# Sums by source: edges sorted by source on the chip, and a gather in place of accumulating writes

**Profiler page.** The page is one execution under the profiler, slowest core; times in us unless marked ns, Lnnn a source line. Parts: engine busy times, 40 slices in busy tenths (PEclk is TensorE's granted clock), DMA queues, the critical chain, the costliest instruction groups (busy, mean ns, idle before and its releaser), DMA issues.

```text
span 7070.1 us, 63169 instructions
## 1 busy us (share of the span) xinstructions
PE 4469.4 (63%) x16498; PEld 3305.6 (47%) x16498; DVE 2887.4 (41%) x8058; ACT 799.5 (11%) x1766; POOL 5051.4 (71%) x4804
## 2 busy tenths in 40 slices
PE   4766779766666665555567555557555554555557
PEld 3555668545444454334446334446444443344336
DVE  8754325655555555321113211114111115555555
ACT  0000002322222223000000000000000000000002
POOL 6777750688888883777775777775777776777774
PEclk9988889888888887777778777778777777867779
DMA  3343443466666666333333333334333336666661
GB/s 104 112 117 116 140 122 110 59 71 71 71 71 72 71 71 170 109 104 105 105 105 118 104 104 105 104 105 123 105 104 105 105 104 185 207 206 205 203 204 48
DMA packets 502148, 817.08 MB, mean 116 GB/s; under 512 B 95860, under 2 KB 372080, under 8 KB 501808
## 3 DMA queue, kind: packets, MB, share of 16 engines
q0 software_dynamic: 300288, 615.29, 38.4%
q1 hardware_dynamic: 201520, 197.71, 8.8%
HBM read 658.77 MB, written 153.86 MB: 115 GB/s over the span
## 4 chain that ended last, share of the span: by engine, by line
POOL 63%; issue 23%; PE 8%; DVE 3%; DMA 2%; SPq 0%; ACT 0%; DVEq 0%; POOLq 0%; ACTq 0%
POOL ring L527 50%; POOL sums_by_src L549 13%; PE high L593 2%; PE acc L680 2%; PE acc L588 2%; PE acc L593 1%; DMA sums_by_src<-ring,E 1%; DVE H L1133 1%; PE high L588 1%; DVE X L1285 0%; PE high L579 0%; DVE onehot L1250 0%; DMA ring<-sums_by_src 0%; PE acc L579 0%; DVE H L1358 0%
## 5 line engine op out<-in xcount | busy, mean ns | idle before, releaser
L680 PE MATMUL acc<-ring,onehot 128*128 x8320 | 2818.7, 498 | 1963.8 <-DVE onehot L1250 1934.3
L680 PEld LDWEIGHTS acc<-ring,onehot 128*128 128x128 f32 x8320 | 1959.5, 246 | 2786.1 <-issue 2446.0
L527 POOL DMA_INDIRECT ring<-table_g,idx_dst x2346 | 2240.9, 955 | 893.5 <-issue 714.1
L1250 DVE TENSOR_TENSOR onehot<-iota_row,dl_dst 128x512 f32<-128x512 f32 x1040 | 717.0, 690 | 2830.1 <-SPq L300 2342.7
L549 POOL DMA_INDIRECT sums_by_src<-ring,E x782 | 1209.4, 1547 | 502.1 <-ACT high L1044 263.1
L527 POOL DMA_INDIRECT ring<-table_x,idx_dst x782 | 765.7, 979 | 269.2 <-issue 267.7
L527 POOL DMA_INDIRECT ring<-in_x_dram,idx_dst x782 | 759.7, 971 | 257.3 <-issue 252.8
L866 PE MATMUL high<-H,ring 128*128 x1664 | 549.7, 488 | 451.3 <-ACT high L1044 434.2
L866 PEld LDWEIGHTS high<-H,ring 128*128 128x128 f32 x1664 | 377.1, 237 | 547.9 <-issue 486.7
L1557 DVE TENSOR_SCALAR ring<-acc,E 128x128 f32<-128x128 f32 x832 | 283.8, 402 | 574.1 <-PE acc L597 574.1
L1261 DVE TENSOR_TENSOR ring<-ring,E 128x256 f32<-128x256 f32 x782 | 280.8, 421 | 421.2 <-DMA ring<-table_x,idx_dst 421.2
(11 more groups left out here) (275 smaller groups left out, 2911.6 us busy)
## 6 DMA issues: line engine op xcount, KB each, us to landing
E<-in_edge_attr_dram SPq DMA_DIRECT2D x781, 128.0 KB, 2.9
ring<-table_g,idx_dst POOLq DMA_INDIRECT x2346, 2.8
ring<-sums_by_src SPq DMA_DIRECT2D x36, 512.0 KB, 5.0
table_g<-H SPq DMA_DIRECT2D x36, 512.0 KB, 5.6
sums_by_src<-ring SPq DMA_DIRECT2D x2, 6272.0 KB, 38.5
ring<-in_x_dram,idx_dst POOLq DMA_INDIRECT x782, 2.8
sums_by_src<-ring,E POOLq DMA_INDIRECT x782, 3.8
ring<-table_x,idx_dst POOLq DMA_INDIRECT x782, 3.3
```

The lines of the kernel that those rows point to most:

```text
L527: pool.indirect_dma_start(out=ring_v[:, b % SLOTS, 0:D], out_offset=None, in_=table[name][:, :], in_offset=bass.IndirectOffsetOnAxis(ap=id ...
L680: pe.matmul(acc4[:, ds(to, width)], onehot[:, (q * BATCH + j) % ONEHOTS, :], ring[:, ds(slot, width)], start=False, stop=True, skip_group_ ...
L1250: last = tt(onehot[:, s:s + BATCH, :], iota_row[:, :].unsqueeze(1).to_broadcast((P, BATCH, P)), dl_ap[which][:, q * BATCH:(q + 1) * BATCH] ...
```

**Old kernel.**

| | us |
|---|---|
| median of the runs | 7086.5 |
| span of the profiled execution | 7070.1 |
| what lies around the span (median less span) | 16.4 |
| TensorE busy | 4469.4 (63%) |
| VectorE busy | 2887.4 (41%) |
| ScalarE busy | 799.5 (11%) |
| GpSimd busy | 5051.4 (71%) |

**Task.**

```python
def segment_sum(rows, seg): return jax.ops.segment_sum(rows, seg, 6250)

# layer 0
h = bn(x @ w1.T + b1)
agg = segment_sum(h[src], dst)
h = gelu(agg @ wr.T + br + h @ wroot.T)
x = layernorm(x + bn(h @ w2.T + b2) + x)
# layer 1: rows of the destination, weighted by the edge, summed by source
y = x @ W
x = layernorm(x + segment_sum(y[dst] * edge_weight[:, None], src) + b)
# layer 2: three times, with a gelu after the first two
g = segment_sum((g @ W)[src] * norm[:, None], dst) + b
# layer 3
x2 = segment_sum(relu(x[src] + edge_attr), dst)
```

**Modification.** The accumulating writes, the three tables sums_by_src, `rows_of_edges`, `late_tables` and VectorE's, TensorE's and ScalarE's loops of the source pass are gone. In their place:

- Beside the first gather VectorE sorts the edges by source. Each edge's source (13 bits) and destination (13 bits) are packed into one float key in nat(0), an array of 128 x 896 in H; its weight is carried along in a second array. A bitonic network of 17 merges sorts 784 x 128 keys. `sort_steps` lists its steps and `plan` places them in the groups q of pairs of the first gather, a budget of SORT_ROOM per group; they lie in q = 1 to 147. A "both" step is one round over all keys: minimum of the two halves, comparison into PSUM (bank 5), copy of the low weights, maximum, and two predicated copies that swap weights where the comparison says so, 448 columns each (392 where the stride lies across rows). For strides across partitions TensorE turns keys or weights by seven transposes into PSUM, and VectorE copies them back (40 such turns); "flip" steps change signs so that all comparisons go one way.
- Then, at q = 148 to 159, `source_tables` makes for the order by source what exists for the order by destination: indices, pairs, one-hot columns and weights. x_duos (the second use of x in the first gather) moves from q = 148 and on to q = 172 and on, and the first pass over x from q = 40 to q = 12 (Y0).
- y is stored as a fifth table in DRAM, and the source pass becomes a pass like the others, with `gather(1)`, `sum_pairs(1)` and `sum_tiles(1)`, that sums into X seeded with the own row and the bias. Its one-hots carry the weight of the edge and are made one by one (four operations of 128 columns).
- The product for g0, `gcn_product(0, ...)`, and the row statistics (`closed_stats`) run beside the end of that pass; layer norm, scaling and stores of g0 come behind it as before.
- SBUF has been repacked for this (names such as by_tile and small), and turned_0 has two buffers for turned rows where the removed code had four.

```diff
+        def sort_steps():
+
+            out = [("flip", -1, 0)]
+            for m in LEVELS:
+                if m >= 7:
+                    out += [("keys_in", m, 0), ("keys", m, m), ("weights_in", m, 0), ("weights", m, m)]
+                    out += [("both", m, b) for b in range(m - 1, 6, -1)]
+                    out += [("keys_back", m, 0), ("keys", m, 6), ("weights_back", m, 0), ("weights", m, 6)]
+                out += [("both", m, b) for b in range(min(m, 5 if m >= 7 else 6), -1, -1)]
+                if m + 1 < len(LEVELS):
+                    out += [("flip", m, 0)]
+            return out
+
...
+        step_q, turn_q = {}, {}
+
+        def plan():
+            q, room = 1, SORT_ROOM
+            for i in range(len(STEPS)):
+                if i in turns:
+                    before = [turn_q[turns[turns.index(i) - 1]]] if turns.index(i) else []
+                    taken = [step_q[turns[turns.index(i) - 1]]] if turns.index(i) else []
+                    at = max([step_q[made_by(i)] + 1] + [t + 1 for t in before + taken])
+                    turn_q[i] = at
+                    if at > q:
+                        room = min(room, 0) + SORT_ROOM
+                        q = at
+                while room <= 0:
+                    q, room = q + 1, room + SORT_ROOM
+                step_q[i] = q
+                room -= sort_cost(i)
+            return q
+
+        SORTED_AT = plan()
+        TB = SORTED_AT + 1
+        X_AT = TB + 24
+
...
+            for g in range(GS):
+                sp.wait_ge(sm("y_rows"), min(T, 4 * g + 4))
+                store_tiles("y", H, g)
...
-            for g in range(-(-T // GT)):
-                t0, t1 = g * GT, min(T, (g + 1) * GT)
-                if g >= 2:
-                    sp.wait_ge(sm("sum_kept"), g - 1)
-                for j in range(SUMS):
-                    load(part[:, g % 2, j, 0:(t1 - t0) * D],
-                         sums[j][0:NP, :].rearrange("(p t) d -> p (t d)", t=T)[:, t0 * D:t1 * D], sm(f"sums_in{g % 2}"))
...
-            pool.wait_ge(sm("rows_known"), 2)
-            pool.wait_ge(sm("sums_in0"), 16 * SUMS)
-            for g in range(GB):
-                pool.wait_ge(sm("rows_out"), g + 3)
-                for b in range(g * BATCH, min(B, (g + 1) * BATCH)):
-                    j = b % SUMS
-                    if b >= SUMS:
-                        pool.wait_ge(sm(f"added{j}"), 16 * (b // SUMS))
-                    pool.indirect_dma_start(
-                        out=sums[j][:, :], out_offset=bass.IndirectOffsetOnAxis(ap=to_b[:, b:b + 1], axis=0),
-                        in_=rows[:, b % (4 * BATCH), :], in_offset=None, compute_op=ALU.add).then_inc(sm(f"added{j}"), 16)
-
-            for n, name in ((2, "g0"), (3, "g1"), (4, "g2")):
+            pool.wait_ge(sm("idx_src_ready"), 1)
+            for n, name in ((1, "y"), (2, "g0"), (3, "g1"), (4, "g2")):
                 pool.wait_ge(*written(name))
...
+                for j in range(KT):
+                    n = P if j < KT - 1 else C - (KT - 1) * P
+                    to = bank[6 + j // 4]
+                    if way == "in":
+                        last = pe.transpose(to[:, j % 4 * P:j % 4 * P + n], source[0:n, j * P:(j + 1) * P], ident[0:n, 0:n])
+                    else:
+                        last = pe.transpose(to[0:n, j % 4 * P:(j % 4 + 1) * P], source[:, j * P:j * P + n], ident[:, :])
...
+                if n == 1:
+                    for j in range(BATCH):
+                        p = q * BATCH + j
+                        last = ts(onehot[:, s + j, :], iota_row[:, :], dl["src"][:, p:p + 1], w_q[:, p:p + 1],
+                                  ALU.is_equal, ALU.mult)
+                else:
+                    last = tt(onehot[:, s:s + BATCH, :], iota_row[:, :].unsqueeze(1).to_broadcast((P, BATCH, P)),
+                              dl_ap[which][:, q * BATCH:(q + 1) * BATCH].unsqueeze(2).to_broadcast((P, BATCH, P)), ALU.is_equal)
...
+            def compare_keys(i, b):
+                regions, _ = pairs_of(keys2[keys_at[i]], b)
+                for at, lo, hi in places_of(regions):
+                    last = tt(mask_of(lo, at), lo, hi, ALU.is_gt)
+                mark(last, "mask")
...
+                for (lo, hi), (to_lo, to_hi) in zip(regions, outs):
+                    tt(to_lo, lo, hi, ALU.min)
...
+                    last = tt(to_hi, lo, hi, ALU.max)
...
+            def keep_low_weights(b):
+                regions, _ = pairs_of(wts, b)
+                for at, lo, hi in places_of(regions):
+                    last = copy(shaped(half_tmp, lo, at), lo)
+                mark(last, "tmp")
+
+            def swap_weights(i, b):
+                regions, _ = pairs_of(wts, b)
+                for at, lo, hi in places_of(regions):
+                    last = nc.vector.copy_predicated(lo, mask_of(lo, at), hi)
+                mark(last, "weights")
+                wait_for("weights")
+                for at, lo, hi in places_of(regions):
+                    last = nc.vector.copy_predicated(hi, mask_of(lo, at), shaped(half_tmp, lo, at))
...
+                elif kind == "both":
+                    wait_for("keys")
+                    low_keys(i, b)
+                    wait_for("weights")
+                    compare_keys(i, b)
+                    keep_low_weights(b)
+                    high_keys(i, b)
+                    wait_for("mask", "tmp")
+                    swap_weights(i, b)
...
                 one_hots(0, q)
-                rows_of_edges(q)
-                late_tables(q)
                 first_pass(q)
                 first_weights(q)
+                key_source(q)
+                for i in steps_at(q):
+                    sort_step(i)
+                source_tables(q)
...
-            for i in range(QB + 2):
-                if i < QB:
-                    if i >= 2:
-                        dve.wait_ge(sm("spread"), i - 1)
-                    for j in range(BATCH):
-                        p = i * BATCH + j
-                        last = ts(diag[:, p % ONEHOTS, :], ident[:, :], src_q[:, p:p + 1], ones[:, 0:1], ALU.mult, ALU.mult)
-                    last.then_inc(sm("diag"), 1)
-                if 1 <= i <= QB:
-                    k = i - 1
-                    if k >= 2:
-                        dve.wait_ge(sm("c_mm"), k - 1)
-                    for j in range(BATCH):
-                        p = k * BATCH + j
-                        ts(onehot[:, p % ONEHOTS, :], iota_row[:, :], dl["dst"][:, p:p + 1], ones[:, 0:1], ALU.is_equal, ALU.mult)
-                    dve.wait_ge(sm("spread"), k + 1)
-                    for j in range(BATCH):
-                        p = k * BATCH + j
-                        last = ts(eqw[:, p % ONEHOTS, :], bank[k % 2][:, j * P:(j + 1) * P], src_q[:, p:p + 1], w_q[:, p:p + 1],
-                                  ALU.is_equal, ALU.mult)
-                    last.then_inc(sm("eqw"), 1)
-                if i >= 2:
-                    k = i - 2
-                    dve.wait_ge(sm("c_mm"), k + 1)
-                    if k >= 2:
-                        dve.wait_ge(sm("o_mm"), (k - 1) * BATCH + 1)
-                    s = k % 2 * BATCH
-                    copy(cT[:, s:s + BATCH, :].rearrange("p s j -> p (s j)"), bank[2 + k % 2]).then_inc(sm("cT"), 1)
...
+                if l == 0:
+                    if d == 0:
+                        dve.wait_ge(*written("y"))
+                    n = len(duo(d)) * D
+                    last = copy(H[:, 2 * d * D:2 * d * D + n], bank[6 + d % 2][:, 0:n])
...
+            for q in range(QB):
+                own_rows(1, q)
+                one_hots(1, q)
+                if q == 6:
+                    dve.wait_ge(sm("w1_sums"), 1)
+                    for h in range(DH):
+                        last = stt(wt["a"][:, h, :], bank[6][:, 0:D], -1.0 / D, wt["a"][:, h, :], ALU.mult, ALU.add)
+                    last.then_inc(sm("w1_centred"), 1)
+                closed_stats(1, q - 1)
+                next_table(0, q)
+            last = closed_stats(1, QB - 1)
+            next_table(0, QB)
+            next_table(0, QB + 1)
+            link(last)
+            layer_norm(3 + NZ)
+            link(tt(ln_w[:, 0, :], rstd[:, :], dis[:, :], ALU.mult))
+            dve.sem_inc(sm("v_scale"), 1)
+            dve.wait_ge(sm("gcn_rows"), ND)
+            for d in range(0, ND, 2):
+                for t in duo(d):
+                    last = ts(tile(H, t), tile(H, t), ln_w[:, 0, t:t + 1], None, ALU.mult)
+                last.then_inc(sm("g0_even"), 1)
+
+            for l in range(1, 3):
```

734 lines of the change are left out of this document (413 added, 321 removed).

**After the run.** New time over old: 0.940, so faster.

The changed kernel takes **6663.9 us** (median of four runs, 6656.7 to 6667.2) against 7087.1 us before: a ratio of 0.940, with a 95% interval from 0.9387 to 0.9413. Forecast were 6624 us and a range from 6555 to 6760. The sign and the size held; 40 us of the forecast gain of 463 did not come. The profiled execution has a span of 6660.5 us, 409.6 less than the one of before.

| part | before, us | after, us | difference | forecast |
|---|---|---|---|---|
| first gather, first to last start | 1000.3 | 1076.3 | +76.0 | +50 |
| convolution and products, to y's last row | 246.7 | 249.2 | +2.5 | 0 |
| source pass, to the first gather of g0 | 1566.6 | 1066.2 | -500.4 | -513 |
| g0, g1, g2, with their turns | 3032.6 | 3036.6 | +4.0 | 0 |
| turn to x3, x3, last part | 1203.6 | 1211.9 | +8.3 | 0 |

A forecast was written before the change was run, and what follows sets the result against it. GpSimd's rate of making indirect DMAs was taken to bound the kernel. Span 7070.1 - 513 (source pass) + 50 (sort beside the first gather) = 6607, plus 16.4 around the span: 6624 us, range 6555 to 6760.

The forecast's parts named there:

- What bounds the kernel: Whole kernel: GpSimd's rate of making indirect DMAs is the length of five of six passes; source pass bound by dearer accumulating writes.
- The source pass: Pass by source, 1566.6 us, replaced by store 3.1, gathers 984.5 and tail 66: 1053.6 us, gain 513 (485 to 520).
- they hide under the 4.7 us: New source pass: VectorE's four weighted one-hots per group hide under the 4.7 us that four gathers take.
- The tail: End of the new source pass: 36.8 plus 5 us, layer norm, scaling and stores; sum 66 us (60 to 85).
- The sort: Beside the first gather: 541 us of sort on VectorE, group 147 ending at 859 us; last gather at 1071, +50 us.
- the bounds given for GpSimd's own pace beside a busy VectorE: First gather, if VectorE kept up: gathers of 1.33 or 1.43 us each, end at 1046 or 1099, +25 or +78 us.
- Behind the sort: First gather after 859 us: GpSimd runs at its own 1.26 us, 42 x 4 gathers, 212 us.
- What lies around the span: Whole run: 16.4 us between the trace's span of 7070.1 and the median of 7086.5, kept for the changed kernel.
- The passes said to be unchanged: Passes g0, g1, g2 and x3: unchanged, 0 us.
- Hidden: Rival, first gather: GpSimd, not VectorE, sets the pace; -17 to +25 us, total 6557 to 6599 us; chance 0.15.
- Dearer rounds: Rival, sort: predicated copy at two passes, or 0.5 us more per group; total 6698 to 6764 us; chance 0.20.
- Blocked descriptors: Rival, first gather: every gather waits for one whole VectorE operation of 0.55 us; +290, 6864 us; chance 0.04.

The follow-up runs named there:

- the expectation above: Written for the changed kernel with crosswise copies and one predicated copy where partners stand 1 or 2 columns apart (57 rounds counted); last gather of the first pass started at 1071.2 us.

**Why the prediction was right, and where its terms missed.**

- **What bounds the kernel: right.** GpSimd's instruction set the length of the source pass; without the adding it took 961 ns, and the kernel before, with nothing else changed, came from 7077.4 to 6646.9 us.
- **The source pass: -513 forecast, -500.4 measured.** The store of y took 3.3 us (1345.81 to 1349.13) for 3.1. The gathers took 1005.6 for 984.5, even beyond the bound of 1002.7: "they hide under the 4.7 us" was true of VectorE's time and left out that the operations lengthen gathers; the two causes, the sums of X and bias and the one-hots, were then taken away one at a time. The tail took 57.3 for 66:

```profile
2387.93 0.23 DVE L1290 TENSOR_TENSOR by_tile<-stats 128x49 f32<-128x49 f32 x1
...
2390.51 6.66 DVE L1809 TENSOR_SCALAR H<-H,by_tile 128x256 f32<-128x256 f32 x25
...
2411.99 1.07 POOL L612 DMA_INDIRECT ring<-table_g,idx_dst  x1 [56.33 <-DMA table_g<-H]
```

Statistics and products end 33.2 us behind the last gather (2387.93 - 2354.7), where I had 36.8 + 5; layer norm (2.6) and burst (21.5) came about as read from the earlier trace rows. So 21 us too few for the gathers were in part made good by 9 too many for the tail.
- **The sort: VectorE at 859 us forecast, 871.3 measured.** The mis-sized term is the predicated copy, 0.55 us against a mean of 0.77: 238 us for 185 with its waits. The other rows were costed some 41 us too high, waits above all (VectorE idle 47 us, for 65). The forecast of where GpSimd stands then held: 610 gathers at 871 us, group 152.5 of 154, with waits for slots. That VectorE's pace makes the whole loss did not hold: with that pace out of the way the first gather still ended at 1069.4 to 1074.7 us, 49 to 54 us later than before, inside the bounds given for GpSimd's own pace beside a busy VectorE (+25 to +78). The two paces lie so close that the +50 would have come out of either.
- **Behind the sort: 212 us forecast, 225.3 measured.** "GpSimd runs at its own 1.26 us" failed: it ran at 226.3/172 = 1.316, its gathers lengthened, above all by the one-hots (9.0 of 11.2 us over 946 ns each). With four gathers more to make this is the rest of the 26 us by which the first gather ended late.
- **What lies around the span: 16.4 us forecast; this was wrong.** The executions of the changed kernel have spans 1.7 to 1.8 us under their times (6662.24 and 6660.5). A later execution of the kernel before has 2.1 us (7075.3 of 7077.41), so the profiled execution of before was most likely quicker than the four timed ones; its own time is not on record. Only 3.4 us lie between span and median after. This gave back 13 of the 53 us that the work took longer than forecast, which was luck.
- **The passes said to be unchanged came 12 us longer.** The second execution of the changed kernel had g0 to g2 in 3029.5 us and x3 in 1015.0, against 3036.6 and 1009.5: executions differ by this much, and no cause was sought.
- **The rivals.** "Hidden" falls by its own sign, the 47 us of waits, though GpSimd's pace was as close to VectorE's as it said. "Dearer rounds" had its condition in the near partners alone (1.14 us in 52 rounds; the expectation above counted five wide ones among them). "Blocked descriptors" had the right mechanism and too wide a reach: a gather waits for the rest of an operation that runs when it starts, and not for every kind (predicated copies and operations with an input in PSUM let it pass), so its price was some 0.09 us a gather, not 0.55. The plain copies, 48 us if held against GpSimd to the full, cost its gathers some 3.
- **Slips in its sums** that change no bound of the range: 552 gathers at 1.25 us end the pass 19 us earlier, not 17, and predicated copies of 2.5 us give 7228 us, not 7241.

**What to carry to other kernels.**

Read what an instruction of the bounding engine costs with and without its extra (here the adding, 0.58 us of 1.54) before looking at the work around it. Work put beside a bounding GpSimd has two prices, the time that it takes and what its operations within SBUF add to the GpSimd instructions that start while they run; one input in PSUM, or the operation placed where GpSimd idles, takes the second away. A mean can hide such a price: look at single instructions, and at what ends just before they do. A time made from one profiled span needs the spans of the timed executions beside it, not the difference to their median.

**What the runs showed of the hardware.**

- An accumulating indirect DMA of 128 rows of 1 KB held GpSimd for 1541 ns, the plain write 961, the gather 947.
- A predicated copy of 448 columns took 0.63 us, and 1.14 where the columns written stand 2 or 4 apart in runs of 1 or 2; two-input operations at the same strides took no longer (0.61 to 0.63). One over 896 columns took 1.14.
- A gather that started while an operation with two inputs in SBUF, a plain copy of 0.38 us within SBUF or a weighted one-hot ran ended 0.82 us after it in most cases, where an undisturbed one takes 0.95. Of the gathers that started with at least 0.18 us of VectorE's operation still to run (changed kernel, 100 to 840 us), 48 of 48 took over 970 ns beside the maximum of the keys, 24 of 28 beside the plain copy and 1 of 112 beside a predicated copy; with the low keys in PSUM, 0 of 64 did beside minimum and maximum.
- It goes the other way too: some twenty plain copies of the sort (L1467) that started 0.58 us into a gather took 0.58 us, for 0.38 elsewhere.
